# Eight-head graph attention on one core: the softmax sums inverted directly into their spread 128x256 form

**Profiler page.** How to read it: one execution, slowest core, us unless ns; L and a number is a source line. 1 busy time by engine, 2 the same in 40 slices (tenths; PEclk the granted TensorE clock), 3 DMA queues, 4 the chain that set the end, 5 groups by cost and what they waited for, 6 DMA issues and landing times. The chain is left out here.

```text
span 4117.2 us, 100927 instructions
## 1 busy us (share of the span) xinstructions
PE 3870.8 (94%) x39024; PEld 3364.9 (82%) x39024; DVE 3081.7 (75%) x6318; ACT 2683.7 (65%) x5110; POOL 1833.8 (45%) x1378
## 2 busy tenths in 40 slices
PE   6999999999995999879999999997899999999997
PEld 4788888888884888769989898986788888888886
DVE  4787888888884666646666666665688888888887
ACT  3898998998993222223333333332789989999996
POOL 6648548547620111146666666663232133133121
PEclk9999999999997999989999999998999999999999
DMA  4323324333321111123333333332434243333320
GB/s 130 78 72 102 101 74 104 99 82 98 89 49 52 40 44 42 58 91 102 98 94 98 94 98 94 98 89 78 118 99 103 75 111 92 92 91 94 87 78 27
DMA packets 193543, 351.15 MB, mean 85 GB/s; under 512 B 29872, under 2 KB 135088, under 8 KB 193072
## 3 DMA queue, kind: packets, MB, share of 16 engines
q1 hardware_dynamic: 191920, 341.56, 30.3%
q10 hardware_dynamic: 1152, 3.15, 0.3%
HBM read 202.00 MB, written 41.94 MB: 59 GB/s over the span
## 5 line engine op out<-in xcount | busy, mean ns | idle before, releaser
L790 DVE CUSTOM_DVE_ANT_0 l_probs<-l_scores,l_penalty 128x1024 f32<-128x1024 f32 x1024 | 1238.1, 1217 | 61.9 <-PE l_turned L650 41.0
L935 ACT ACTIVATE l_probs<-l_probs,l_row_min 128x1024 f32<-128x1024 f32 x1024 | 1187.1, 1159 | 64.8 <-DVE l_row_min L790 47.6
L650 PE MATMUL l_turned<-l_ident,l_probs 128*128 128x128 f32 x8192 | 1089.8, 276 | 15.5 <-DVE l_probs_t L766 8.9
L650 PEld LDWEIGHTS l_turned<-l_ident,l_probs 128*128 128x128 f32 x8192 | 922.0, 141 | 184.4 <-issue 100.0
L766 ACT COPY l_probs_t<-l_turned 128x512 f32<-128x512 f32 x1536 | 848.4, 589 | 72.1 <-PE l_turned L650 71.1
L629 PE MATMUL l_scores<-l_k_stack,l_q_stack 96*128 96x512 f32 x2048 | 704.3, 430 | 34.1 <-DVE l_row_min L790 17.0
L1418 POOL TENSOR_SCALAR l_penalty<-l_adj 128x1024 f32<-128x1024 int32 x128 | 467.4, 3652 | 290.8 <-DVE l_row_min L1587 282.9
L669 PE MATMUL l_summed<-l_probs_t,l_values 128*32 128x128 f32 x16384 | 500.3, 274 | 1.5 <-ACT l_probs_t L766 1.5
L766 DVE COPY l_probs_t<-l_turned 128x512 f32<-128x512 f32 x512 | 352.0, 688 | 185.1 <-PE l_turned L650 182.0
L229 POOL TENSOR_SCALAR l_moments<-l_moments 128x1 f32<-128x1 f32 x256 | 81.7, 319 | 907.2 <-DVE l_moments L224 906.5
L1548 ACT ACTIVATE l_probs<-l_probs,l_row_min 128x1024 f32<-128x1024 f32 x128 | 147.4, 1151 | 495.6 <-DVE l_row_min L1587 495.6
(11 more groups left out here) (207 smaller groups left out, 7954.0 us busy)
## 6 DMA issues: line engine op xcount, KB each, us to landing
l_penalty<-adj SPq DMA_DIRECT2D x128, 512.0 KB, 3.7
l_adj<-adj SPq DMA_DIRECT2D x128, 512.0 KB, 3.8
l_k_stack<-l_part_high SPq DMA_DIRECT2D x256, 128.0 KB, 2.4
l_q_stack<-l_part_high SPq DMA_DIRECT2D x240, 128.0 KB, 2.4
l_k_stack<-l_part_low SPq DMA_DIRECT2D x128, 128.0 KB, 2.4
l_x_in<-after SPq DMA_DIRECT2D x16, 1024.0 KB, 6.8
after<-l_result SPq DMA_DIRECT2D x128, 128.0 KB, 3.8
l_q_stack<-l_part_low SPq DMA_DIRECT2D x120, 128.0 KB, 2.4
```

What stands on the lines that cost most here:

```text
L650: op = nc.tensor.transpose(turned[half % 2][:, j * P:(j + 1) * P], probs[:, item % RING, k * P:(k + 1) * P], ident[:])
L790: nc.vector.tensor_tensor_reduce(out=probs[:, item % RING, :], in0=scores[item % 2][:], in1=penalty[:, tile, :], scale=1.0, scalar=3.0e38, ...
L935: nc.scalar.activation(probs[:, item % RING, :], probs[:, item % RING, :], ACT.Exp, bias=row_min[:, head:head + 1], scale=-1.0, accum_out= ...
```

**Timings so far.**

| | before |
|---|---|
| median of 3 runs | 4125.43 us (4118.53 to 4125.69) |
| the profiled execution | 4118.98 us, span 4117.2 us |
| PE (TensorE) busy | 3870.8 us, 94% |
| DVE (VectorE) busy | 3081.7 us, 75% |
| ACT (ScalarE) busy | 2683.7 us, 65% |
| POOL (GpSimd) busy | 1833.8 us, 45% |

**Computes.**

```python
q = (x @ Wq + bq).reshape(b, n, H, HD)          # H = 8, HD = 32; k and v likewise
scores = jnp.einsum('bnhd,bmhd->bhnm', q, k) * scale
scores = jnp.where(mask, -inf, scores)
attn = jax.nn.softmax(scores, axis=-1)
h = jnp.einsum('bhnm,bmhd->bnhd', attn, v).reshape(b, n, d)
y = h @ Wo + bo + x
return layer_norm(y) * gamma + beta
```

**Modification.** The 128x8 inversion in place and the copy that spread its result become one inversion, which reads the eight sums with a broadcast of 32 and writes all 256 elements of a partition. The semaphore between the two is gone. This is done once for each of the 64 output tiles of layer 0 and of layer 3.

```diff
-        s_reciprocal = m.sem("reciprocal")
...
                     sums = row_sum[:, g % 2, t, :]
                     dve.wait_ge(s_probs, ITEMS * g + GROUP_ITEMS + GROUP * (t + 1))
-                    nc.vector.reciprocal(sums, sums).then_inc(s_reciprocal, 1)
-                    dve.wait_ge(s_reciprocal, n + 1)
                     if n:
 
                         dve.wait_ge(s_side, index["factor", n - 1] + 1)
-                    nc.vector.tensor_copy(
+                    nc.vector.reciprocal(
                         inverse[:].rearrange("p g (h d) -> p g h d", d=HEAD_DIM),
                         sums.rearrange("p (g h) -> p g h", h=GROUP).unsqueeze(3)
                         .to_broadcast([P, GROUPS, GROUP, HEAD_DIM])).then_inc(s_inverse, 1)
```

**Outcome.** The edit cost 3.3% of the run time.

| | before | after |
|---|---|---|
| median | 4123.66 us (4118.53 to 4125.69, 4 runs) | 4258.48 us (4251.07 to 4263.94, 4 runs) |
| ratio | | 1.0328, 95% interval 1.0309 to 1.0347 |
| the profiled execution, span | 4117.2 us | 4262.2 us |
| PE busy | 3870.8 us | 3906.2 us |
| DVE busy | 3081.7 us | 3217.3 us |

The kernel became 135 us slower. VectorE's busy time grew by about as much, 3217.3 - 3081.7 = 135.6 us, but that alone does not say that its work set the time; the first experiment separates the two. TensorE has the same 39,024 matmuls and, between the two profiled executions, 145 us more of span. Of these 110 us are added idle time (246 us before, 356 now), and 35 us are longer busy time of the same matmuls.

What follows compares the result with a forecast made beforehand. TensorE was taken to set the pace, waiting for a row minimum behind VectorE's longer inversion. About 0.8 us a tile over 128 tiles, given as 105 us, led to 4,230 us, 8 in 10 between 4,192 and 4,262.

Steps and rivals of the forecast that it cites:

- That TensorE sets the pace and VectorE's slack does not help: 3000 to 3500 us: TensorE busy 496 of 500 us; VectorE's slack counts only ahead of the value TensorE wants next.
- The length of the inversion: On VectorE, per output tile: 256 elements take 152 + 255 x 5.86 = 1,650 ns, so 0.99 us more.
- The 0.1 to 0.25 us a tile that TensorE would absorb: At TensorE's wait for the row minimum: 0.88 us more copy idled it 0.63; about 0.2 us taken off each tile.
- The forecast's own product, 128 x 0.8: Over 128 output tiles: about 0.8 us delay each, averaged over stretched copies, given as 105 us in all.
- The way in which it might not have been slower: VectorE's 0.7 us slack ahead of turned-weight copies and the missing semaphore hop absorb the delay: 4,125 us; within 0.2%, chance 0.05.

Runs made afterwards that it cites:

- the first experiment: The changed kernel with the 128x256 inversion moved down VectorE's list, from ahead of least(item + 4) to just ahead of least(item + 6): 4125.49 us.

**Why the prediction had the direction and the place right and the loss too small.**

Forecast were 4,230 us, 4,192 to 4,262, and slower; measured were 4258.48, near the upper end. The loss is 135 us, where 105 were summed up. Two terms were off: the inversion was taken a little too short, and what TensorE absorbs was taken too large.

**The cause.** The spreading inversion inverts each of eight sums 32 times, at 6.2 ns an element: 1.744 us in place of 0.659. It stands on VectorE directly ahead of the row minimum that releases TensorE's next scores, and TensorE, which sets the pace, waits. With the same inversion moved behind two row minima, ahead of the third, and nothing else changed, the kernel took 4125.49 us against 4118.99 of the kernel before: about 95% of the loss goes with the place.

**That TensorE sets the pace and VectorE's slack does not help: right.** In 3000 to 3500 us TensorE's busy time fell from 496 to 478 us while VectorE's was 436 and then 430. With the inversion moved, VectorE was busy 459 and TensorE 497. The inversion's time costs almost nothing there, and almost all of it two row minima further up.

**The length of the inversion, 1,650 ns extrapolated from 152 for one element and 193 for eight: close, 5% short.** It measured 1,744. Two short instructions gave 5.9 ns an element; the long ones give 6.2, and an inversion of 64 elements took 542 ns, on the same line. Broadcasting has no part in it: over 256 adjacent elements it took 1,753 ns. Per tile this puts the addition at 1.085 us rather than 0.99, 12 us in all. The Trainium skill, "VectorE: DVE Perf Modes", section "First, the fixed hardware budget", says that the reciprocal is a hardware divide run with a repeat count of 8 in the same pipe that does the simple operations. The trace agrees in kind: an inverted element costs 6.2 ns where the copy moves 256 of them in 294 ns.

**The 0.1 to 0.25 us a tile that TensorE would absorb: this step failed.** It was read from one tile in which a stretched copy took 0.88 us more and left TensorE idle for 0.63. The same tile, read from one output tile to the next, absorbs nothing. This is the timeline of the kernel before, VectorE:

```profile
3302.32 0.19 DVE L846 RECIPROCAL l_row_sum<-l_row_sum 128x8 f32<-128x8 f32 x1
...
3302.75 1.22 DVE L790 CUSTOM_DVE_ANT_0 l_probs<-l_scores,l_penalty 128x1024 f32<-128x1024 f32 x1
...
3321.22 0.19 DVE L846 RECIPROCAL l_row_sum<-l_row_sum 128x8 f32<-128x8 f32 x1
...
3341.02 0.19 DVE L846 RECIPROCAL l_row_sum<-l_row_sum 128x8 f32<-128x8 f32 x1
```

Behind the short copy the next tile comes after 18.90 us, behind the long one after 19.80: 0.90 us later for 0.88 us of copy. So the idle time shown beside TensorE's scores is shorter than the delay. The ends of matmuls are modelled in the trace and reach into it: in the changed kernel the last matmuls of the output start 0.12 us apart and are shown 0.28 us long. That accounts for 0.16 us of the difference of 0.25; the rest was not isolated. In the changed kernel the period grew from 18.90 to 20.09 us, while the stretch from the start of the pair or inversion to the row minimum grew from 0.43 (3302.32 to 3302.75, and so in the other tiles with an unstretched copy) to 1.66 us (3312.31 to 3313.97). Of 1.23 us about 0.05 are absorbed. Kernels in which the stretch was lengthened otherwise lost at least their sum: 0.35 us more of inversion (45 us in 128 tiles) cost 51 us, and 1.19 us of unrelated row statistics (152 us) cost 172.

**The sum, mended.** The forecast's own product, 128 x 0.8, is 102 us and not the 105 that it was given as. The longer inversion adds 12 us to it and the smaller absorption, 0.05 in place of 0.2 us, 19. Together that is 128 x (1.085 - 0.05) = 132 us, against 135 measured. The same sum per tile gives 1.03 us; with the old pair put back in 16 of the 128 tiles, the other 112 cost 114 us, 1.02 each.

**The way in which it might not have been slower, later slack and a missing semaphore hop: did not happen.** VectorE still waits 0.64 to 0.70 us ahead of most of its copies of turned weights, as before. That idle time comes behind TensorE's stall and does not win it back: the next output tile is late by nearly the whole addition. What the missing hop saves is inside the stretches of 0.43 and 1.66 us compared above.

**Not looked at beforehand: the ends of the layers.** There an output tile falls on every unit, and TensorE waits for VectorE's `scale_heads`, which stands behind the inversion as well. In the timeline of TensorE the wait for `scale_heads` was 0.67 us before (L863) and is 1.99 us at the same place in the changed kernel (L860). First before, then after:

```profile
4060.59 0.39 PE L85 MATMUL l_side<-l_wo_high,l_heads_high 128*128 128x256 f32 x1 [0.67 <-DVE l_heads L863]
```
```profile
4184.23 0.74 PE L628 MATMUL l_scores<-l_k_stack,l_q_stack 96*128 96x512 f32 x2 [1.66 <-DVE l_row_min L789]
...
4195.70 0.58 PE L85 MATMUL l_side<-l_wo_high,l_heads_high 128*128 128x256 f32 x1 [1.99 <-DVE l_heads L860]
4196.08 0.41 PE L86 MATMUL l_side<-l_wo_low,l_heads_high 128*128 128x256 f32 x1
```

With the old pair back in these 16 tiles alone the kernel took 4238.45 us, 20 us less, or 1.25 us a tile instead of 1.03. So the ends add 3 or 4 us to the total; as the 20 us may be 10 to 30, that figure is rough.

**What to carry to other kernels.**

Price an inversion by the elements it writes, and do it before the values are spread, not after: on eight sums it took 0.19 us, on 256 copies of them 1.74. On an engine that is not the bottleneck, ask which instruction of the bottleneck waits for what stands next in the list; the same 1.74 us cost 135 us in one place and 7 us behind two more row minima. And to see how much of a delay is absorbed, measure the period from one repetition to the next in a trace, not the idle time shown beside one instruction.

**What the runs showed of the hardware.**

The copy that was removed is stretched under GpSimd's instructions, the inversion is not. The timeline of the kernel before (GpSimd and VectorE):

```profile
949.69 2.38 POOL L587 TENSOR_TENSOR l_penalty<-l_penalty,l_edge 128x1024 f32<-128x1024 f32 x1
...
950.28 1.95 DVE L851 COPY l_inverse<-l_row_sum 128x256 f32<-128x256 f32 x1
```

The copy ends at 952.23, with GpSimd's instruction over at 952.07, and takes 1.95 us instead of 0.29. This happened in 31 of 128 tiles and cost 22 us of VectorE time in all. The changed kernel in a like moment:

```profile
668.49 2.45 POOL L586 TENSOR_TENSOR l_penalty<-l_penalty,l_edge 128x1024 f32<-128x1024 f32 x1
669.20 1.74 DVE L848 RECIPROCAL l_inverse<-l_row_sum 128x256 f32<-128x256 f32 x1
```

All 128 inversions took 1.736 to 1.754 us, also under GpSimd's instructions. The Trainium skill, "SBUF — State Buffer", section "SBUF: two separate sides", says that a VectorE instruction in a two-port mode, or one with two SBUF inputs beside a GpSimd instruction that reads SBUF, and GpSimd take a shared pair of ports as an exclusive lock for a whole instruction. The copy agrees, as it ends 0.16 us behind GpSimd's instruction, and so do the maxima of a tile with itself added behind the copy: three of them took 4.21 us where 1.21 is usual.

TensorE's granted clock fell after stalls of 1.7 to 2.0 us at the end of a layer: it was 0.83 in 4180 to 4200 us, a stretch partly at 1.2 GHz, and a 128x256 matmul there took 0.41 us where it takes 0.28 at a granted clock of 1.00 (2.4 GHz). With the old pair back in these tiles the clock there stayed at 1.00. The stalls of 0.91 us in the middle of a layer left it at 1.00. The Trainium skill, "TensorE: Matmul & The Clock Gate", section "Part 1: The HAM clock gate", says that the throttled clock is the default and activity releases it; the fall after a stall agrees.
